# Token-major query/key projection and an on-chip transposition in a fused decoder layer

**Profiler page.** How to read it: one execution, slowest core, us unless ns; L and a number is a source line. 1 busy time by engine, 2 the same in 40 slices (tenths; PEclk the granted TensorE clock), 3 DMA queues, 4 the chain that set the end, 5 groups by cost and what they waited for, 6 DMA issues and landing times.

```text
span 330.5 us, 3989 instructions
## 1 busy us (share of the span) xinstructions
PE 224.0 (68%) x1322; PEld 124.8 (38%) x1322; DVE 203.3 (62%) x473; ACT 158.4 (48%) x253; POOL 78.6 (24%) x81
## 2 busy tenths in 40 slices
PE   0013664057666675676584639999789989999992
PEld 0012453011222222232222226666566436889440
DVE  1999779279398878988765853445356365333133
ACT  1689655941489794877528435564333202111000
POOL 1169897360044442532011100000001010000000
PEclk9999999555599999999876968999899999999997
DMA  7940749999000000000000000000000000000000
GB/s 245 396 190 0 276 150 82 93 149 92 1 2 2 0 1 2 1 2 1 0 2 1 0 2 2 2 0 3 0 0 2 0 33 0 34 2 0 0 32 32
DMA packets 10932, 15.13 MB, mean 46 GB/s; under 512 B 1441, under 2 KB 8513, under 8 KB 10401
## 3 DMA queue, kind: packets, MB, share of 16 engines
q1 hardware_dynamic: 10912, 14.89, 20.5%
HBM read 12.20 MB, written 2.62 MB: 45 GB/s over the span
## 4 chain that ended last, share of the span: by engine, by line
PE 46%; DVE 28%; DMA 9%; issue 7%; ACT 5%; POOL 2%; SPq 2%; DVEq 0%; POOLq 0%; ACTq 0%
PE dve_bank L700 18%; PE dve_bank L721 6%; DMA qk_stack<-qk_scratch 4%; DVE mrow L1152 4%; PE pv_bank L721 4%; DVE region_a L1176 3%; PE pv_bank L636 3%; PE dve_bank L578 3%; DVE mhalf L1159 3%; DVE stats L976 2%; DMA qk_stack<-maxT 2%; PE st_bank L608 2%; POOL rstd L911 2%; PE dve_bank L533 2%; PE dve_bank L660 2%
## 5 line engine op out<-in xcount | busy, mean ns | idle before, releaser
L700 PE MATMUL dve_bank<-tern,w_gu 128*128 128x256 f16 (+1 forms) x528 | 61.8, 279 | 0.7 <-DVEq L1258 0.5
L1152 DVE TENSOR_REDUCE mrow<-dve_bank 128x2 f32<-128x512 f32 x64 | 42.9, 688 | 24.7 <-PE dve_bank L578 22.6
L700 PEld LDWEIGHTS dve_bank<-tern,w_gu 128*128 128x128 f16 (+1 forms) x528 | 53.2, 103 | 11.0 <-DVEq L1258 1.5
L911 POOL TENSOR_TENSOR rstd<-mv,small 128x1 f32<-128x1 f32 x16 | 9.2, 577 | 177.5 <-DVE mv L979 177.0
L578 PE MATMUL dve_bank<-qk_stack 128*128 128x256 f16 x128 | 28.4, 321 | 23.9 <-DMA qk_stack<-qk_scratch 10.5
L843 ACT ACTIVATE probs<-st_bank 128x1024 f32<-128x1024 f32 x32 | 32.6, 1018 | 21.3 <-PE st_bank L622 21.1
L918 POOL TENSOR_TENSOR w_gu<-region_a,w_gu 128x512 f16<-128x512 f32 (+1 forms) x24 | 26.6, 1109 | 60.6 <-ACT w_gu L830 60.6
L886 ACT ACTIVATE trig<-dve_bank,small 128x256 f32<-128x256 f32 (+1 forms) x22 | 10.4, 472 | 43.6 <-PE dve_bank L700 43.6
L507 PE MATMUL act_bank<-ident,tmp 128*128 128x128 bf16 x48 | 6.1, 267 | 34.3 <-DVE tmp L1070 24.2
L1254 DVE SCALAR_TENSOR_TENSOR trig<-trig,dve_bank 128x256 f32<-128x256 f32 (+1 forms) x22 | 9.2, 420 | 31.7 <-ACT trig L886 31.5
L578 PEld LDWEIGHTS dve_bank<-qk_stack 128*128 128x128 f16 x128 | 10.6, 105 | 42.3 <-DVE mrow L1152 15.9
(11 more groups left out here) (164 smaller groups left out, 381.4 us busy)
## 6 DMA issues: line engine op xcount, KB each, us to landing
w_gu<-ctx SPq DMA_DIRECT2D x2, 1024.0 KB, 11.2
qk_stack<-qk_scratch SPq DMA_DIRECT2D x8, 256.0 KB, 8.9
region_a<-wT SPq DMA_DIRECT2D x1, 1536.0 KB, 8.2
state<-x SPq DMA_DIRECT2D x2, 512.0 KB, 6.4
region_a<-woT SPq DMA_DIRECT2D x1, 1024.0 KB, 11.0
out<-state SPq DMA_DIRECT2D x4, 256.0 KB, 2.0
packed_down<-qd SPq DMA_DIRECT2D x1, 768.0 KB, 7.6
w_gu<-qg SPq DMA_DIRECT2D x1, 688.0 KB, 5.0
```

Of the source, the lines that this page charges most:

```text
L700: last = pe.matmul(dve_bank[k][0:w, m * S:(m + 1) * S], lhs, rhs[:, c, tokens], start=(c == 0 and n == 0), stop=(c == DC - 1 and n == 2))
L1152: dve.tensor_reduce(mrow[:, q, 0, 2 * pair:2 * pair + 2], dve_bank[k][:, :].rearrange("p (e k) -> p e k", e=2), AX.X, ALU.max).then_inc(ba ...
```

**Timings so far.**

| what | before |
|---|---|
| time, median of 3 runs (lowest to highest) | 332.71 us (331.85 to 334.78) |
| span of the profiled execution | 330.5 us |
| busy: TensorE / VectorE / ScalarE / GpSimd | 224.0 / 203.3 / 158.4 / 78.6 us |
| mean granted TensorE clock, share of full | 0.906 |
| same, from 60 to 90 us / 200 to 240 us | 0.50 / 0.97 |
| TensorE busy, 60 to 90 us / 200 to 240 us | 15.17 of 30 / 37.56 of 40 us |
| VectorE busy, 60 to 90 us / 120 to 150 us | 16.05 of 30 / 25.75 of 30 us |
| transfers of `qk_scratch` to `qk_stack` | 8 of 256 KB, median 8.9 us from issue to landing |

**Task.**

```python
normed = layernorm(x) * ln_w + ln_b
q = bitlinear(normed, Wq)      # 32 heads of 16; rows rounded to 8 bits, weights to -1, 0, 1
k = bitlinear(normed, Wk)      # 8 heads of 16, each shared by 4 query heads
v = bitlinear(normed, Wv)
q, k = rope(q), rope(k)        # x * cos + rotate_half(x) * sin
attn = softmax(q @ k.T / 4) @ v
x = layernorm(x + bitlinear(attn, Wo))
x = layernorm(x + fake_quant(x) @ fake_quant(ctx))
x = layernorm(x + (silu(x @ Wg) * (x @ Wu)) @ Wd)   # 4-bit weights, INTER = 1376
```

**Modification.** Projection and rotation now have tokens on the partitions (`qkv`); VectorE applies cosine and sine, ScalarE makes the high half, GpSimd the low half, VectorE duplicates them (`dup`), TensorE transposes blocks of two heads (`qkT`), and VectorE and ScalarE copy them into `q_stack` and `k_stack`. A head has 64 rows there, and two heads lie on the 128 partitions. The scratch tensor and both kinds of transfers are gone. The maximum is subtracted by four further matmuls in each `st` step, with a selector (`sel`) as weights. `Wo` is scaled in a step of its own, later than before, and the load of the feed-forward weights follows it. The one-hot rows are made by 4 GpSimd operations in place of 19. The last `down` rows have a buffer of their own.

```diff
 def make_plan():
 
     ctx = [("ctx_op", (b, part, k)) for b in range(B) for part in range(2) for k in range(4)]
-    plan = [("const", 0), ("wsum", 0), ("ln1_stats", 0), ("ln1", 0), ("xqT", 0), ("xqT", 1), ("ln1_stats", 1),
-            ("wscale", 0), ("ln1", 1)] + ctx[:3] + [("xqT", 2)] + ctx[3:4] + [("xqT", 3)] + ctx[4:10] + \
-           [("weights", 0), ("rowscale", 0), ("rowscale", 1), ("indices", 0)]
-    ctx = ctx[10:]
-    between = [("v", t) for t in range(TILES)] + [("onehots", n) for n in range(3)]
-    for b in range(B):
-        for c in (QKC - 1, *range(QKC - 1)):
-            plan += [("qk", (b, c))] + between[:1]
-            between = between[1:]
-            if (b, c) in ((1, QKC - 4), (1, QKC - 3), (1, QKC - 2)):
-                plan += [("scale_power", c - (QKC - 4))] + ctx[:1]
-                ctx = ctx[1:]
-    plan += [("qk_end", 0)]
-    plan += [("split", 0)] + ctx[:2] + [("ints", 0)]
-    ctx = ctx[2:]
+    plan = [("const", 0), ("wsum", 0), ("ln1_stats", 0), ("ln1", 0), ("trig", 0), ("xqT", 0), ("xqT", 1), ("indices", 0), ("wscale", 0),
+            ("weights", 0), ("ln1_stats", 1), ("qkv", 0), ("v", 0), ("qkv", 1), ("v", 1), ("wosum", 0), ("ln1", 1),
+            ("dup", 0), ("dup", 1), ("qkT", 0), ("qkT", 1), ("xqT", 2), ("xqT", 3), ("qkv", 2), ("v", 2), ("qkv", 3), ("v", 3),
+            ("wo", 0)] + [("onehots", n) for n in range(3)] + ctx[:4] + [("dup", 2), ("dup", 3), ("qkT", 2), ("qkT", 3)] + ctx[4:8] + \
+           [("scale_power", n) for n in range(3)] + [("split", 0), ("ints", 0)]
+    ctx = ctx[8:]
 
...
-        qk_stack = sb("qk_stack", [P, B, HEADS + KV, S], FP16)
+        q_stack = sb("q_stack", [P, B, QB_BLOCKS, S], FP16)
+        k_stack = sb("k_stack", [P, B, K_BLOCKS, S], FP16)
+        sel = sb("sel", [P, REP, P], FP16)
...
-        w_down = [region_a[:, FC * S + j * D:FC * S + (j + 1) * D] for j in range(DOWN_EARLY)] + \
-                 [qk_stack[:, :, :, :].rearrange("p b h t -> p (b h t)")[:, 2 * j * D:2 * (j + 1) * D].bitcast(F32)
-                  for j in range(FC - DOWN_EARLY)]
+        w_down = [region_a[:, FC * S + j * D:FC * S + (j + 1) * D] for j in range(DOWN_EARLY)]
+        down_rest = sb("down_rest", [P, FC - DOWN_EARLY, D], F32)
+        w_down += [down_rest[:, j, :] for j in range(FC - DOWN_EARLY)]
+
+        turn = down_rest[:, :, :].rearrange("p a n -> p (a n)")
+        rot = [turn[:, n * QK:(n + 1) * QK] for n in range(2)]
+        turned = [turn[:, (2 + n) * QK:(3 + n) * QK] for n in range(2)]
+        halves = [turn[:, (4 + 2 * n) * QK:(6 + 2 * n) * QK].bitcast(FP16).rearrange("p (k a d) -> p k a d", a=4, d=DH)
+                  for n in range(2)]
...
-                if kind == "qk":
-                    b, c = i
-                    halves += 1
-                    sp.wait_ge(halves_ready, halves)
-                    n = 2 if c == QKC - 1 else 1
-                    sp.dma_start(scratch[b, c:c + n].rearrange("c p a t -> p c (a t)"),
-                                 qk_halves[b][:, c:c + n, :, :].rearrange("p c a t -> p c (a t)")).then_inc(scratch_ready, 16)
-                    if halves % QKC == 0:
-                        sp.wait_ge(scratch_ready, 16 * halves)
-                        for r, a, kc in ((0, 0, QKC - 1), (1, 0, QKC), (2, 1, QKC), (3, 1, QKC - 1)):
-                            dst = qk_stack[DH * r:DH * (r + 1), b, :, :]
-                            src = scratch[b, :, :, a, :].rearrange("c (j d) t -> d (c j) t", d=DH)
-                            sp.dma_start(dst[:, 0:HEADS, :], src[:, 0:HEADS, :]).then_inc(stack_ready[b], 16)
-                            sp.dma_start(dst[:, HEADS:, :], src[:, kc * KV:(kc + 1) * KV, :]).then_inc(stack_ready[b], 16)
...
-                if kind == "rowscale" and i == B - 1:
-                    sp.wait_ge(w_ready, 2)
+                if kind == "wo":
+                    sp.wait_ge(wo_ready, 1)
                     sp.dma_start(s_f32[0:96, :], sc_all).then_inc(in_sc, 16)
...
-                if kind == "maxT":
-                    s = i
-                    sp.wait_ge(abank_done, taken["maxT", s, s])
-                    b, h0 = s // SETS, SET * (s % SETS)
-                    for a in range(2):
-                        sp.dma_start(qk_stack[4 * DH + a:4 * DH + a + 1, b, h0:h0 + SET, :],
-                                     maxT[SET * a:SET * (a + 1), s % 2, :]).then_inc(m_stacked[s % 2], 16)
...
+                if kind == "qkv":
+                    t = i
+                    pe.wait_ge(w_ready, 1)
+                    pe.wait_ge(abank_done, taken["xqT", t, t])
+                    a = pairs.fill(pe)
+                    for kc in range(DC):
+                        x_cols = rowT[:, kc, t * P:(t + 1) * P]
+                        pe.matmul(st_bank[:, 2 * a, :], x_cols, w_q[:, kc, WQ:WK], start=(kc == 0), stop=(kc == DC - 1))
+                        last = pe.matmul(st_bank[:, 2 * a + 1, 0:WV - WK], x_cols, w_q[:, kc, WK:WV],
+                                         start=(kc == 0), stop=(kc == DC - 1))
+                    last.then_inc(pair_full, 1)
+                if kind == "qkT":
+                    t = i
+                    pe.wait_ge(dup_ready, 2 * (t + 1))
                     k = ring.fill(pe, bank_free)
-                    for u in range(TPB):
-                        last = pe.matmul(dve_bank[k][:, u * P:(u + 1) * P], ones[:, :], diag[:, TPB * b + u, :], start=True, stop=True)
+                    both = halves[t % 2]
+                    dst = dve_bank[k][:, :].bitcast(FP16)
+                    for n in range(K_BLOCKS):
+                        src = both[:, HEADS + 2 * n:HEADS + 2 * n + 2, :, :].rearrange("p k a d -> p (k a d)")
+                        last = pe.transpose(dst[:, n * P:(n + 1) * P], src, identh[:, :])
                     last.then_inc(bank_full, 1)
-                if kind == "qk":
-                    b, c = i
-                    pe.wait_ge(w_ready, 1)
-                    pe.wait_ge(abank_done, taken["xqT", TPB * b + TPB - 1, TPB * b + TPB - 1])
-                    k = ring.fill(pe, bank_free)
-                    for a, w in enumerate((w_q, w_swap)):
-                        for kc in range(DC):
-                            last = pe.matmul(dve_bank[k][:, a * S:(a + 1) * S], w[:, kc, c * P:(c + 1) * P],
-                                             rowT[:, kc, b * S:(b + 1) * S], start=(kc == 0), stop=(kc == DC - 1))
-                    last.then_inc(bank_full, 1)
+                    a = pairs.fill(pe)
+                    dst = st_bank[:, 2 * a:2 * a + 2, :].rearrange("p a n -> p (a n)").bitcast(FP16)
+                    for n in range(QB_BLOCKS):
+                        src = both[:, 2 * n:2 * n + 2, :, :].rearrange("p k a d -> p (k a d)")
+                        last = pe.transpose(dst[:, n * P:(n + 1) * P], src, identh[:, :])
+                    last.then_inc(pair_full, 1)
...
+                    half, r0 = pair % 2, REP * j + 2 * (pair // 2)
+                    rows = slice(64 * half, 64 * half + 64)
                     for e in range(2):
-                        h = h0 + 2 * pair + e
-                        last = pe.matmul(dve_bank[k][:, e * S:(e + 1) * S], qk_stack[:, b, h, q * P:(q + 1) * P],
-                                         qk_stack[:, b, HEADS + h // REP, :], start=True, stop=True)
+                        last = pe.matmul(dve_bank[k][:, e * S:(e + 1) * S], q_stack[rows, b, r0 + e, q * P:(q + 1) * P],
+                                         k_stack[rows, b, j, :], start=True, stop=True)
...
-                        last = pe.transpose(dst[0:2 * SET, q * P:(q + 1) * P],
-                                            mhalf[:, q, :, :].rearrange("p a h -> p (a h)"), identh[:, :])
+                        last = pe.transpose(dst[:, q * P:(q + 1) * P], mhalf[:, q, :], identh[:, :])
...
+                    r0 = 2 * part
                     for e in range(2):
-                        h = h0 + 2 * (2 * part + e)
-                        last = pe.matmul(st_bank[:, 2 * a + e, :], qk_stack[:, b, HEADS + h // REP, kc * P:(kc + 1) * P],
-                                         qk_stack[:, b, h:h + 2, :], start=True, stop=True)
+                        rows = slice(64 * e, 64 * e + 64)
+                        pe.matmul(st_bank[:, 2 * a + e, :], k_stack[rows, b, j, kc * P:(kc + 1) * P],
+                                  q_stack[rows, b, REP * j + r0:REP * j + r0 + 2, :], start=True, stop=False)
+                    for r in range(2):
+                        for e in range(2):
+                            rows = slice(64 * e, 64 * e + 64)
+                            last = pe.matmul(st_bank[:, 2 * a + e, r * S:(r + 1) * S], sel[rows, r0 + r, :], maxT[rows, s % 4, :],
+                                             start=False, stop=(r == 1))
...
+                if kind == "qkv":
+                    t = i
+                    pairs.take()
+                    act.wait_ge(turned_ready, t + 1)
+                    if t >= 2:
```

(158 more changed lines are left out.)

155 lines of the change are left out of this document (67 added, 88 removed).

**Predicted.** Transfers were taken to bound the kernel where the change acts. Gains of 5 us to the first maximum and 7 us from the maxima's transfer, less 4 us for selector matmuls, made 8 us less: about 324 us, between 313 and 333.

**Outcome.** Change in run time: +9.1%.

The kernel became slower: 363.86 us (median of 4 runs, 361.72 to 364.23) against 333.75 us for the kernel before beside it, a ratio of 1.0905 with a 95% interval of 1.0839 to 1.0970. The forecast was 324 us with a range of 313 to 333.

What follows compares the result with a forecast made beforehand.

Steps and rivals of the forecast that it cites:

- Up to the first row maximum 5 us were to be gained: Front of the kernel: first row maximum estimated near 62 us instead of 67, a gain of 5 us.
- VectorE no longer waits: Before the first maximum: with the transfers gone VectorE would not wait, although all four tiles stand ahead in its list.
- The sum of the new work: VectorE's added work ahead of the first maximum: 5.8 us per tile of 128 tokens, 23 us for four tiles.
- The gain of 7 us from the transfer of the maxima: Before the first exponential: 7.4 us for the first maxima becomes a selector product of under 1 us.
- the 28.7 us that the forecast took to be bound by transfers: Front: halves written out, read back and waited for until 67.1 us, first maxima's trip until 85.0 us; VectorE about half busy.
- The 4 us that the selector's four matmuls were to give back: Sequence 1's attention beside the feed-forward part: 8 st steps, 32 more matmuls at 0.126 us each, cost 4 us.
- That sequence 0's attention, bound by VectorE, would hide its share of the selector: Sequence 0's attention: bound by VectorE, it should hide its share of the four added matmuls per st step.
- The rival that was named: Tile steps run one behind the other, feed-forward weights late: first maximum at 75 us, time 337 us; slower given 0.11.

**Why the prediction was wrong.**

The forecast was 324 us, 8 us faster; measured were 363.86 us against 333.75. Up to the first row maximum 5 us were to be gained, and 18.9 were lost (86.8 us for 67.9). From there to the first exponential 7 us were to be gained, and 3.4 were lost. Sequence 0's attention took 8.0 us more, which the forecast had at nothing, and all that follows 1.6.

**The main cause is the front of the kernel, and in it work that is not the projection.** The first exponential came at 108.4 us instead of 86.1. The largest single part was the step that makes the one-hot rows, which the change had merged from 19 small GpSimd operations into 4 wide ones and put ahead of a square root that the weight rounding waits for: the rounding began at 33.9 us instead of 28.2. With the step moved behind the second normalisation and still merged the kernel took 363.46 us, because two VectorE roundings that take 0.76 us together then lasted 9.16 us beside the wide operations; with the 19 small operations in that same place the roundings took 0.76 us again and the kernel 350.83 us. Reordering the context operations, Wo, the scale powers and the one-hot evictions then gave 342.48 us. So 21.4 of the 30.1 us come back with projection, transposition and selector untouched: 12.6 from the small operations, 8.4 from the order, 0.4 from the first move. The 12.6 are not all the cause's own: in the two traces 9.0 us came off ahead of the first exponential, and 4.9 in sequence 0's attention, at a higher granted clock whose reason is open (below).

**"VectorE no longer waits", with the first maximum near 62 us: this step failed.** The forecast added up VectorE's new work and took its idle time for gone. The sum of the new work was fair (18.5 us measured for 23 forecast), but a sum is an end time only if the engine is fed. Up to the first maximum VectorE was idle for 22.3 of 67.9 us before, and for 29.6 of 86.8 us after. It was also counted as busy for 11.6 us more, of which 7.7 are three one-column operations held off by GpSimd. From the first weight rounding at 33.9 us on, waiting for the other queues, it was busy for 37.0 of 52.9 us. Even in the kernel with the small operations and the mended order, the first maximum came at 71.6 us, later than the 67.9 us of before, and VectorE was idle for 23.7 us until then. So the transfers went and the waiting stayed. There the chain goes through VectorE, TensorE and ScalarE twice, once for each half of the tokens. That this hand-over costs the rest of the front is read from that chain; no run took it away.

**The merged one-hot rows were not priced at all.** The diff showed 4 operations in place of 19, and I took fewer as better. Nineteen operations of 0.60 us (median, before) are 11.4 us; the four took 4.77 + 6.38 = 11.15 us. By these prices GpSimd gained 0.25 us (as they ran, held up by VectorE in part, the nineteen took 16.9 us). VectorE lost 7.7 us where the change had put the step, with GpSimd's own list the longer delay there, and 9.6 us behind the second normalisation.

**The gain of 7 us from the transfer of the maxima was over-read.** That transfer was in the chain with 7.40 us, but VectorE was busy for 5.9 of the 8.3 us around it, with eight further maxima, which have to be done in any case. Only 2.4 us of it were idle. The same holds for the 20.4 us between the last projection and the first maximum: VectorE was busy for 11.7 us, ScalarE for 14.4, GpSimd for 13.0. So of the 28.7 us that the forecast took to be bound by transfers, VectorE was idle for 11.1. That its work there had to go somewhere is argued from these rows; the stretch itself shows that no gain came. After the change the stretch from the first maximum to the first exponential became longer, 21.6 us for 18.2, since ScalarE now did eight context operations (9.4 us) there, and with the mended order it was 18.5 us.

**The 4 us that the selector's four matmuls were to give back were a mis-sized term.** A score step became 0.10 us longer, not 0.5, so eight of them 0.8 us and not 4, because the two score matmuls lie on different 64-row halves and overlap. With the selector left out the kernel took 365.28 us, no faster, but at a lower clock in sequence 0's attention, so its cost there is not isolated.

**That sequence 0's attention, bound by VectorE, would hide its share of the selector and so take no longer failed too.** It took 80.5 us instead of 72.5. Leaving the added matmuls out did not help: the stretch then took 83.0 us, at a clock of 0.77. The mean granted clock was 0.97 of full before and 0.85 after, a mixture of stretches at full and at half clock, and the lower level stands in the rows. After:

```profile
146.66 1.87 PE L644 MATMUL pv_bank<-probs,v_rows 128*32 128x512 f32 x8
```

Before:

```profile
112.35 1.07 PE L636 MATMUL pv_bank<-probs,v_rows 128*32 128x512 f32 x8
```

These eight matmuls of probabilities and values took about 1.9 us in four of the nine steps of this stretch after the change, where the chain that ended last waits for them, and 1.1 us in all nine before. With no instruction of the attention changed, the stretch took 75.7 us at 0.93 in the kernel with the 19 small operations (one step of nine at 1.9 us), and 80.6 us at 0.85 in the one with the merged operations in the same place. That a lower clock and a longer stretch come together is shown for these. Why less was granted is open. A guess is that TensorE has less to do, since the scores load 64 rows for 128 and overlap: with each maximum's matmul doubled the clock rose to 0.93. But the stretch then took 81.5 us, so no run shows that the loss can be bought back.

The rival that was named, steps of a tile one behind the other and late weights, with 337 us, had the right direction, but 4 us for the 30.1 measured. Its steps one behind the other are what the chain shows; late weights are not, as no transfer stands in the chain that ended last between the first projection matmul (37.2 us) and the first exponential.

**What to carry to other kernels.**

Before counting a transfer in the chain as a gain, look at what every engine does under it: only the idle time of the engine that is busy next can come back, and work that was hidden there needs a new place in each queue. In a kernel whose engines walk fixed lists, one long step ahead of a small result that others need delays all of them (here the weight rounding by 11.5 us), and moving it helps only where its new place does no harm (0.4 us came off here). Price every operation that a diff touches, also those beside its subject, by what it holds off: here four wide GpSimd operations in place of nineteen saved 0.25 us of GpSimd work and held VectorE off for 7.7 to 9.6 us.

**What the hardware showed that I had not expected.**

**Wide GpSimd operations stop VectorE; small ones hardly.** Beside the 6.38 us comparison a pair of one-column VectorE operations lasted 5.76 us, and in its later place, beside the same comparison (6.43 us), one VectorE rounding of 0.42 us lasted 6.59. Beside 19 operations of 0.60 us a pair of VectorE operations lasted 1.02 us where it takes 0.88 alone. The small ones waited themselves: before the change the longest of them took 2.18 us, beside a VectorE rounding of 1.76 us. The Trainium skill, "SBUF — State Buffer", section "Who interferes with whom", says that the two engines share a pair of ports, for which some kinds of VectorE operation contend, and of those in a two-port mode that "Whoever issues first gets the shared pair for the whole instruction; the other **fully blocks** (not throttle)." The 6.59 us beside 6.43 us agree with it; in which mode the rounding ran is not in the trace. By it a small operation could hold VectorE for its whole 0.60 us; the runs show 0.1 us.

**Matmuls on the two 64-row halves overlap.** Two score matmuls of 512 columns took 0.23 us on different halves and 0.44 us on all rows. The Trainium skill, "TensorE: Matmul & The Clock Gate", section "Part 3: Packing small matmuls — row/col tiling", says that matmuls placed on different tiles of the array run at the same time; the trace agrees.

**Less work for TensorE went with a lower clock and a longer loop, in one trace each.** Without the selector the granted clock of sequence 0's attention fell from 0.85 to 0.77 and the stretch grew from 80.5 to 83.0 us; with the maximum's matmuls doubled the clock was 0.93 and the stretch 81.5 us.
